# Regrouping the batches of an attention and expert kernel, respacing its last tiles, and swapping the order of two code paths

## The diff under test

The groups go from 4, 6, 11, 11 batches to 4, 7, 10, 11, so group boundaries lie at 4, 11 and 21; the number of tiles stays 156 (23, 35, 47, 51 in place of 23, 31, 51, 51). The tiles of the last group follow each other every 3 half units in place of 10/3, so the last one's output is at half unit 575 in place of 591. The gathers of the last group are queued in slot 29 in place of 30, and its combines are spread over slots 30 and 31 as five and four, with two left for the end, in place of four, four and three. TensorE and ScalarE have the usual path first in the program and the other one behind the Else; the flag is inverted for that by one more small VectorE operation, and the work on the last batch's tail is moved into both paths.

```diff
-SIZES = (4, 6, 11, 11)
+SIZES = (4, 7, 10, 11)
...
 TILE_HALF = 70
-X_HALF = {TILE_HALF + 10 * j // 3: j for j in range(TILES)}
+X_HALF = {TILE_HALF + (10 * j // 3 if j < TILE0[NG - 1] else 10 * TILE0[NG - 1] // 3 + 3 * (j - TILE0[NG - 1])): j
+          for j in range(TILES)}
...
-          23: (15, 16), 24: (17, 18), 25: (19, 20), 30: tuple(range(21, NB))}
+          23: (15, 16), 24: (17, 18), 25: (19, 20), 29: tuple(range(21, NB))}
...
-           30: (21, 22, 23, 24), 31: (25, 26, 27, 28)}
-COMBINE_LAST = (29, 30, 31)
+           30: (21, 22, 23, 24, 25), 31: (26, 27, 28, 29)}
+COMBINE_LAST = (30, 31)
...
             pe.wait_ge(setup, ALL_SETUP)
-            general_path = pe.value_load(big_i[0:1, 0:1], min_val=0, max_val=1)
+            usual_path = pe.value_load(small_i[0:1, 0:1], min_val=0, max_val=1)
...
-            with pe.If(general_path):
+                for step in ("pv_t", "a_t", "attn_out"):
+                    misc_work[step](LAST)
+
+            with pe.If(usual_path):
+                all_sequences(False)
+            with pe.Else():
                 all_sequences(True)
-            with pe.Else():
-                all_sequences(False)
-            for step in ("pv_t", "a_t", "attn_out"):
-                misc_work[step](LAST)
...
+            def all_sequences(general):
                 for b in range(NB):
-                    seq(b, True)
+                    seq(b, general)
+                pv_evacuate(LAST)
+                aT_evacuate(LAST)
+
+            with act.If(usual_path):
+                all_sequences(False)
             with act.Else():
-                for b in range(NB):
-                    seq(b, False)
-            pv_evacuate(LAST)
-            aT_evacuate(LAST)
+                all_sequences(True)
...
                 dve.tensor_copy(big_i[:], big[:]).then_inc(setup, 1)
+                dve.tensor_scalar(small_i[:], big[:], -1.0, 1.0, ALU.mult, ALU.add).then_inc(setup, 1)
```

More of the change, by code:

```diff
@@ L66 @@
 SETUP = steps(CONSTANT_ONE=2, IOTA=8, BLANK=2, EGATE=1, MHALF=1, NMAX=1, EPS=1, QMUL_K=T, VALUE_ONES=10, ID16=1, IDB=1, NEG=3, GNEG=1,
-              GABS=1, GMAX=1, GSIGN=1, BIG=1, GTINY=1, BIG_INT=1, GAIN=1, QMUL=T, LAM=2, WO_A=1, WO=1, LESS_LAST=1, FM=1)
+              GABS=1, GMAX=1, GSIGN=1, BIG=1, GTINY=1, BIG_INT=2, GAIN=1, QMUL=T, LAM=2, WO_A=1, WO=1, LESS_LAST=1, FM=1)
 ALL_SETUP = SETUP["FM"]
@@ L234, in moe_attention_kernel @@
         big_i = sb("big_i", [P, 1], I32)
+        small_i = sb("small_i", [P, 1], I32)
         gsgn = sb("gsgn", [P, H])
@@ L899, in _ @@
             act.wait_ge(setup, ALL_SETUP)
-            general_path = act.value_load(big_i[0:1, 0:1], min_val=0, max_val=1)
+            usual_path = act.value_load(small_i[0:1, 0:1], min_val=0, max_val=1)
             prep_exps(0)
@@ L905, in _ @@
                                      ACT.Copy).then_inc(w1_shifted, 1)
-            with act.If(general_path):
+            def all_sequences(general):
                 for b in range(NB):
-                    seq(b, True)
+                    seq(b, general)
[3 more added lines that the diff above has]
+                all_sequences(False)
             with act.Else():
-                for b in range(NB):
-                    seq(b, False)
-            pv_evacuate(LAST)
-            aT_evacuate(LAST)
+                all_sequences(True)
         @block.gpsimd
```

## The program it belongs to

```python
x = L0_attn_x                       # 32 batches x 256 tokens x 128
xn = _layernorm(x, axis=-1)
x = x + attn(xn) + ffn(xn)
# attn: 16 query heads, 4 key heads, RMS norm, rotation, gain; with the halves of q, k, v
a1 = _causal_attn(q1, k1, v1, scale, mask)
a2 = _causal_attn(q2, k2, v2, scale, mask)
y = jnp.concatenate([a1 - lp * a2, a1 + lp * a2], axis=-1) ...  @ Wo.T
# ffn: top 2 of 8 experts of 256 hidden units
h = relu(jnp.einsum('ebsd,edh->ebsh', xm, W1) + b1)
y = jnp.einsum('ebsh,ehd->ebsd', h, W2) + b2
out = jnp.sum(y * scores, axis=0)
```

## Baseline

| | before |
|---|---|
| median of 3 runs | 829.92 us (829.59 to 832.09) |
| the profiled execution | 832.06 us, span 830.2 us |
| TensorE busy | 685.1 us (83%) |
| VectorE busy | 608.8 us (73%) |
| ScalarE busy | 508.7 us (61%) |
| GpSimd busy | 295.1 us (36%) |
| mean granted TensorE clock | 0.907 |

### Profiler output for the unedited kernel

How to read it: one execution, slowest core, us unless ns; L and a number is a source line. 1 busy time by engine, 2 the same in 40 slices (tenths; PEclk the granted TensorE clock), 3 DMA queues, 4 the chain that set the end, 5 groups by cost and what they waited for, 6 DMA issues and landing times.

```text
span 830.2 us, 28385 instructions
## 1 busy us (share of the span) xinstructions
PE 685.1 (83%) x10932; PEld 429.7 (52%) x10932; DVE 608.8 (73%) x2275; ACT 508.7 (61%) x930; POOL 295.1 (36%) x302
## 2 busy tenths in 40 slices
PE   3387579979999979958999898987899999999770
PEld 2144245656666656535566555655555555665340
DVE  6769878887898887864778987656577777666732
ACT  0234635656676656646776666756678778888450
POOL 1400562017400447760111221777273330000774
PEclk9677767999999998998999999989999999999885
DMA  5800045574333334414433333543465554441222
GB/s 157 241 1 2 1 141 189 184 240 140 132 119 109 128 129 142 165 58 156 139 127 118 125 126 119 162 139 120 152 192 164 165 163 141 140 139 46 71 78 63
DMA packets 111589, 106.33 MB, mean 128 GB/s; under 512 B 13252, under 2 KB 86100, under 8 KB 111191
## 3 DMA queue, kind: packets, MB, share of 16 engines
q1 hardware_dynamic: 101960, 87.41, 32.1%
q0 software_dynamic: 8192, 16.79, 6.8%
q10 hardware_dynamic: 1296, 0.23, 0.2%
HBM read 25.34 MB, written 33.04 MB: 70 GB/s over the span
## 4 chain that ended last, share of the span: by engine, by line
PE 35%; DVE 29%; POOL 15%; issue 12%; ACT 4%; DMA 2%; SPq 1%; ACTq 1%; POOLq 0%; DVEq 0%
POOL x_slots L933 10%; PE pvbank L695 8%; POOL yg L948 5%; PE misc L525 3%; DVE hl L1322 3%; PE sbank L618 2%; DVE partial L1314 2%; PE misc L544 2%; PE ybank L728 2%; ACT probs L815 2%; DVE xn L1094 2%; DVE kpad L1276 1%; PE sbank L622 1%; PE hbank L716 1%; PE misc L574 1%
## 5 line engine op out<-in xcount | busy, mean ns | idle before, releaser
L815 ACT ACTIVATE probs<-sbank 128x1024 f32<-128x1024 f32 x320 | 327.4, 1025 | 67.4 <-PE sbank L618 25.1
L695 PE MATMUL pvbank<-probs,vw 128*32 128x128 f32 (+1 forms) x6144 | 220.3, 272 | 5.3 <-ACT probs L815 5.0
L948 POOL DMA_INDIRECT yg<-y_slots,pos_i x128 | 124.3, 971 | 167.6 <-DMA y_slots<-y_sb 97.2
L695 PEld LDWEIGHTS pvbank<-probs,vw 128*32 128x32 f32 x6144 | 135.5, 114 | 52.7 <-issue 22.4
L933 POOL DMA_INDIRECT x_slots<-xhl,pos_i x128 | 127.7, 997 | 83.3 <-DVE pos_i L1156 45.8
L825 ACT ACTIVATE y_sb<-ybank,y_scale 128x128 f32<-128x128 f32 x156 | 57.4, 368 | 108.1 <-PE ybank L733 105.2
L1322 DVE SCALAR_TENSOR_TENSOR hl<-hbank,hh 128x256 f16<-128x256 f32 x156 | 65.5, 420 | 75.3 <-ACT hh L830 71.4
L920 POOL TENSOR_TENSOR rstd<-vare,mhalf 128x2 f32<-128x2 f32 x32 | 22.5, 704 | 275.6 <-DVE vare L1063 274.9
L820 ACT ACTIVATE xgT<-ybank 128x256 f16<-128x256 f16 x156 | 60.6, 389 | 39.0 <-PE ybank L705 36.3
L830 ACT ACTIVATE hh<-hbank 128x256 f16<-128x256 f32 x156 | 59.9, 384 | 39.1 <-PE hbank L718 37.6
L525 PE MATMUL misc<-wproj_sb,xnT 128*128 128x232 f32 x128 | 40.8, 450 | 28.5 <-DVE xnT L1099 25.8
(11 more groups left out here) (181 smaller groups left out, 1294.4 us busy)
## 6 DMA issues: line engine op xcount, KB each, us to landing
wst<-wpack SPq DMA_DIRECT2D x156, 288.0 KB
xg<-x_slots SPq DMA_DIRECT2D x156, 64.0 KB
y_slots<-y_sb SPq DMA_DIRECT2D x156, 64.0 KB
x_slots<-zeros_h SPq DMA_DIRECT2D x2, 3264.0 KB, 13.2
out_y<-partial SPq DMA_DIRECT2D x32, 128.0 KB
x_slots<-xhl,pos_i POOLq DMA_INDIRECT x128, 2.2
yg<-y_slots,pos_i POOLq DMA_INDIRECT x128
x_slots<-zeros_h SPq DMA_DIRECT2D x1, 1984.0 KB, 12.8
```

What stands on the lines that cost most here:

```text
L695: last = pe.matmul(pvbank[32 * r:32 * r + 32, gp, q0:q0 + nq], window, ring[:, c:c + nq], start=(kind == LOW0 and n == 0), stop=(n == 1 an ...
L815: nc.scalar.activation(dst[:], src[:], ACT.Exp).then_inc(probs_ready, 1)
L948: pool.indirect_dma_start(yg[n % YG][:, t, k, :], None, y_slots[g], bass.IndirectOffsetOnAxis(ap=pos_i[:, k, c:c + 1], axis=0))\
```

## On the chip

Change in run time: -2.7%.

The changed kernel takes 810.1 us (median of four runs, 805.29 to 811.23) against 831.0 us before (four runs, 829.59 to 833.45): a ratio of 0.9734, 95% interval 0.9686 to 0.9783, or 18 to 26 us less. The work is the same (10932 matmuls in both); TensorE is busy for 85% of a shorter span.

The account below looks back on a forecast made before the run. The prediction took the end to be bound by GpSimd's serial gathers behind the last expert tile's store. From 829.9 us it took 8, 13 and 3 us and added 2, giving 808 us, range 800 to 817.

Parts of the forecast that it names:

- the end is the store of the last expert tile plus a fixed train on GpSimd: At the kernel's end: span is the last tile's store plus about 63.5 us, with 44 gathers back to back.
- The wait for the third group's first tile: TensorE's 8.2 us wait for the third group's first weights: expected gone with four fewer scatters ahead, 8 us.
- The last tile 16 half units earlier: Last expert tile moves from half unit 591 to 575: 18 us less about 5 for squeezed tiles, 13 us.
- The price of 1 us for each squeezed tile: Last group's closer tiles: about 1 us lost, an estimate, for each of five tiles squeezed in front.
- The rival: TensorE cannot take denser tiles; five combines in batch 30 delay batch 31's keys: about 834 us, slower given 0.03.
- The order of the two paths: Near 28 us, the jump over unused code shows up to 4.72 us of issue; 3 us gained, rest swallowed.
- Given back at the end: Last group's gathers: batch 30 moves only 8 us, so the fifth batch may wait 1 to 2 us.
- The second group's later count: Second group's count now also waits for the second row block of its slot, about 1 us lost.

## Looking back

### Why the prediction was right, and where its terms were off

The forecast was 808 us, 22 us less, as a sum of 8 us for a wait that goes, 13 us for a last tile that comes earlier, 3 us for the order of the two paths, and 2 us given back. The measured time is 810.1 us, 20.9 us less by medians and 23.1 us by the two traces. The mechanism held. The terms were off by 1.6 to 2.7 us each, two of them one way and two the other, so that the sum came out 2 us from the measured time is in part luck.

- **The main cause is what was named: the end is the store of the last expert tile plus a fixed train on GpSimd.** The 44 gathers of the last group run back to back, one every 1.27 us before and 1.28 after, and from the first one to the end of the span it is 63.5 us before and 63.9 us after. The first gather behind that store moved 23.5 us forward, and the end 23.1 us. In the traces of all six kernels that ran, with first gathers between 743 and 771 us, the end is 63.4 to 64.7 us behind the first gather. The attention of the last batch, whose final add is at 796.9 us after, did not take over, since the last combine still waited for its gathers and began at 802.4 us.
- **The wait for the third group's first tile: 8 us forecast, 10.7 measured.** With groups of 4, 7, 10, 11 alone the kernel took 824.77 us, ratio 0.9895 (0.9844 to 0.9947), and its trace gains 10.7 us in the one batch in which TensorE had stood, between the tails of batches 11 and 12 (a tail is read at the VectorE reciprocal that opens it). The step that was mis-sized took the wait at its own 8.2 us and left out that the granted clock was 0.50 for over 5 us behind it. Calling that tile 12 half units later, with the old groups, took 824.48 us, ratio 0.9869 (0.9811 to 0.9928), and the wait went although the scatters ended as late as before: it was a tile called too early.
- **The last tile 16 half units earlier: 13 us forecast, 11.1 measured after and 11.4 alone.** The closer tiles and their new slots alone took 823.99 us, ratio 0.9863 (0.9815 to 0.9911). The forecast was 18 us for 16 half units, at a mean pace of 1.14 us, less 5 for five tiles squeezed in front. Where these half units lie, they took 16.3 us before (eight of ScalarE's exponentials, one to two half units, from 745.11 to 761.42). At the first of these the lead of the attention had fallen from 12.4 to 8.2 us, so the closer tiles cost about 4. That leaves 12 us; from the issue of the last store to the first gather it was 3.0 us in place of 2.5, and the rest stays open. The price of 1 us for each squeezed tile was an estimate without a row behind it, and it did not come as an even price: from the tail of batch 22 to the next, and from that of batch 25, with seven tiles in place of six, it took 0.3 and 0.2 us longer. From the tail of batch 24 to the next it took 2.8 us longer; there TensorE waited 1.7 us for VectorE, and the granted clock behind the wait was 0.57. The rival, that the full TensorE could not take the closer tiles and the end came out slower, named a real loss and the wrong size; its five combines in one batch did not hold the keys of batch 31, whose tail came 17.1 us earlier.
- **The order of the two paths: 3 us forecast, about 0.5 us by the traces, and by the times not resolved.** Alone it took 832.79 us in twelve runs, ratio 0.998 (0.9946 to 1.0014); these times exclude neither 3 us nor nothing. In the traces the changed kernel is 1.7 us ahead at the tail of batch 11 and the kernel with the new groups and the old order 1.2 us. The first scores do come 4.5 us earlier, but VectorE normalises the next rows at the same time as before (32.8 us and 32.7), and of the lead 2.4 us is left at the tail of batch 0 and 0.1 us at that of batch 1, behind the weight set-up. Here the forecast took a gap on the chain of waits at over half its length although other engines hold what follows: in the slices from 62 to 104 us it is VectorE that is fullest, with 9 and 8 tenths, and not TensorE with 7 and 5. The Trainium skill, "Advanced Engine Details and Errata", section Control Flow Timing, puts a compare-and-branch at about 108 ns; here the first matmul behind it waited 5.46 us when its path lay second in the program and 0.88 us when it lay first, so the branch at that figure would be a small part of the gap. The kernels with the usual path second load instructions in the gap, and those with it first do not.
- **Given back at the end: 2 us forecast, 0.4 measured.** The forecast let batch 30 come 8 us earlier; the attention came 12.4 us earlier there, so the combine freed its buffer nearly in time. The fifth batch's first gather started 0.61 us behind the one before it in place of the usual 0.30, and 1.30 us with the closer tiles alone, where the attention had gained nothing and the train took 64.7 us. The second group's later count shows nothing in the leads of batches 5 to 11.

The parts add up: 0.9895 x 0.9863 x 0.998 = 0.974, where the whole change has 0.9734; each of the three has an interval of about 0.3 to 0.5% either way. By the traces it is 1.7 us ahead at the tail of batch 11, 10.7 and 11.1 us by the two steps, and 0.4 us given back.

### What to carry to other kernels

Where the end is a train of equal transfers behind one last event, move the event, and nearly every microsecond reaches the end (23.1 of 23.5 us here) until something else holds it. Call work at the place in the program where its inputs will be there: a tile called too early stopped TensorE for 8.2 us here, and another 2.4 us went in the slow matmuls behind it, so read the granted clock of the stretch after a wait before you price the wait. An early start is worth only what is left of it behind the next stretch that another engine bounds.

### What the runs showed of the hardware that was not expected

After a wait of 1.7 us TensorE's granted clock was 0.57 in the next 4 us; after one of 8.2 us it was 0.50 for 5 us and more. The length of the wait alone does not tell: in the same execution of the changed kernel TensorE waited 1.8 us for a tile's low part at 600 us, and the clock stayed at 1.00. The first line has the waits from 600 to 604 us, the second the busy times behind it.

```profile
PE ybank L731 <- DVE hl L1328: 1.8, 1, 1.8
```

```profile
602.00:606.00 4.00, 3.64 (x58) 2.52 (x59) 2.49 (x9) 3.04 (x8) 2.64 (x3) 1.00 0.51 157
```

The set-up stretch, in which TensorE is not full, varies from one execution to the next by more than some of the parts measured here. Against the trace of before, the tail of batch 5 came 1.2 us earlier after the change and 4.7 us later with only the last tiles changed, where the code up to there is that of before. The granted clock from 130 to 145 us was 0.80 before, 0.99 after and 0.50 in that experiment:

```profile
130.00:145.00 15.00, 15.00 (x142) 8.02 (x140) 11.18 (x46) 5.90 (x9) 2.14 (x3) 0.50 0.57 183
```

```profile
130.00:145.00 15.00, 13.12 (x236) 7.70 (x226) 14.14 (x56) 8.29 (x13) 0.06 (x1) 0.99 0.67 213
```

The first is the experiment with the last tiles alone, with 142 matmuls in the stretch, the second the kernel after, with 236. The kernel before spread from 827.76 to 837.58 us in 17 runs of one chip; the mean granted clock was 0.914 and 0.921 in the two fastest and 0.897 to 0.911 in the others. That the clock of the set-up makes the spread was not tried. Comparing traces by their steps rather than by their ends takes it out.
